# Three of eight table groups summed by TensorE with a matrix of ones, and the weights loaded in four parts

## What was changed

Groups 1, 3 and 5 lie transposed in memory, two rows' 64 numbers over the 128 partitions. For each pair TensorE multiplies the 128x128 block with a 128x2 matrix of ones and zeros, 16 products a group, between the one-hot products; ScalarE copies the sums out of PSUM two tiles later. The first weight is loaded in three parts instead of one, ident and select ahead of it. A medium piece waits for its own slot alone. The quotients of the medium ids are computed ahead of the first `low_bits`, and the first pick stands ahead of the first sum of gathered rows. The pieces are 26, 24, 24, 24 rows for 25, 25, 24, 24. The `T` kind of pieces, `SUMS_EARLY`, `TSUMS` and `BEFORE_W` are in the code and unused.

```diff
+TURNED = {1: (10, 12), 3: (15, 17), 5: (21, 23)}
-PIECES = ((0, 25), (25, 50), (50, 74), (74, 98))
+PIECES = ((0, 26), (26, 50), (50, 74), (74, 98))
+KINDS = ['VVVA', 'VVVA', 'VVVA', 'VVVA']
+PLACES = (0, 1, 2, 3, 4, 5, 6, 7, 0, 1, 2, 3, 4, 5, 6, 7)
...
@@ block.sync
+            def group_free(g):
+                if g in TURNED:
+                    sp.wait_ge(turned_sum, 1 + list(TURNED).index(g))
+                else:
+                    sp.wait_ge(rows_used, 1 + SUMS_FIRST.index(g))
             for g, (q, n, first, used) in enumerate(GROUPS):
                 if g >= RING:
-                    sp.wait_ge(rows_used, g - RING + 1)
+                    group_free(g - RING)
...
+            def load_piece(n):
+                slot = PLACES[n]
+                before = max((b for b in range(n) if PLACES[b] == slot), default=None)
+                if before is None and slot < IN_LOW:
+                    for ring in range(slot * SLOT // (R * DIM), min(RING, -(-(slot + 1) * SLOT // (R * DIM)))):
+                        group_free(NG - RING + ring)
+                elif before is None:
+                    sp.wait_ge(w_lo_ready, min(NZ + 1, -(-(slot - IN_LOW + 1) * SLOT // (2 * H1))))
...
             sp.wait_ge(quot_ready, 1)
-            sp.dma_start(stage[:, 0:KC * H1], w1).then_inc(ld_w, 16)
-            sp.dma_start(stage[:, KC * H1:KC * H1 + H1 // P * H2], w2).then_inc(ld_w, 16)
             sp.dma_start(ident[:, :], c_ident).then_inc(ld_ident, 16)
             sp.dma_start(select_w[:, :, :], c_select).then_inc(ld_select, 16)
+            for k in range(NZ):
+                sp.dma_start(stage[:, 2 * k * H1:2 * (k + 1) * H1], w1[:, 2 * k * H1:2 * (k + 1) * H1]
+                             ).then_inc(ld_w[k], 16)
...
+            sp.dma_start(stage[:, KC * H1:KC * H1 + H1 // P * H2], w2).then_inc(ld_w[NZ], 16)
...
-            sp.wait_ge(rows_used, NG)
-            for n in range(NM * NP):
-                if n == IN_LOW:
-                    sp.wait_ge(w_lo_ready, NZ + 1)
...
@@ block.scalar, after the one-hot tile `at`
+                    for i, (group, places) in enumerate(TURNED.items()):
+                        if places[1] == at:
+                            act.wait_ge(turned_sum, i + 1)
+                            here = slice(group * R, (group + 1) * R)
+                            used = GROUPS[group][-1]
+                            nc.scalar.activation(small_sums[0:used, here], ps[0:used, B_GROUP, here],
+                                                 ACT.Copy).then_inc(turned_used, 1)
...
-            act.wait_ge(ld_w, 16 * NW)
             for k in range(NZ - 1):
+                act.wait_ge(ld_w[k], 16)
...
@@ block.vector
             for g in range(NG):
-                sum_group(g)
+                if g not in TURNED:
+                    sum_group(g)
-                if g == 2:
+                if g == LOW_BITS_AT:
                     dve.wait_ge(ld_ids_s, 16)
                     dve.wait_ge(ld_pow2, 16)
+                    medium_low()
                     low_bits(0)
...
+            pick(0, slice(0, TPC), X)
             sum_gathered(0)
-            pick(0, slice(0, TPC), X)
             cut_step_sums(0)
-            medium_low()
...
@@ block.tensor
+            def sum_turned_group(i, group):
+                used = GROUPS[group][-1]
+                pe.wait_ge(ld_rows[group], 16)
+                pe.wait_ge(ones_made, 1)
+                if i:
+                    pe.wait_ge(turned_used, i)
+                for r in range(0, R, 2):
+                    ins = nc.tensor.matmul(ps[0:used, B_GROUP, group * R + r:group * R + r + 2],
+                                           rows[:, group % RING, r * DIM:r * DIM + used], ones_2[:, :],
+                                           start=True, stop=True)
+                ins.then_inc(turned_sum, 1)
...
                 nc.tensor.matmul(ps[0:used, at % HOT_BANKS, :], onehot_w[0:QK, g, 0:used],
                                  quot[:, b * 512:(b + 1) * 512], start=True, stop=True).then_inc(bcast_ready, 1)
+                for i, (group, places) in enumerate(TURNED.items()):
+                    if places[0] == at:
+                        sum_turned_group(i, group)
```

More of the change, by code:

```diff
@@ L33 @@
 LOADED = [-(-g[-1] // 16) * 16 for g in GROUPS]
+TURNED = {1: (10, 12), 3: (15, 17), 5: (21, 23)}
+LOW_BITS_AT = 2
+SUMS_FIRST = [g for g in range(NG) if g not in TURNED]
 MEDIUM = [f for f, v in enumerate(VOCABS) if v == 12500]
@@ L50 @@
 XCOLS = NBLOCK * R
-PIECES = ((0, 25), (25, 50), (50, 74), (74, 98))
-NP, NPV = len(PIECES), len(PIECES) - 1
-ACT_ROWS = range(*PIECES[-1])
-MRING = 8
+PIECES = ((0, 26), (26, 50), (50, 74), (74, 98))
+NP = len(PIECES)
+KINDS = ['VVVA', 'VVVA', 'VVVA', 'VVVA']
+NPIECE = NM * NP
 IN_LOW = 6
+PLACES = (0, 1, 2, 3, 4, 5, 6, 7, 0, 1, 2, 3, 4, 5, 6, 7)
 SLOT = PIECES[0][1] * DIM
+BEFORE_W = 0
+SUMS_EARLY = 0
 SUMS = [(1, 2, 1, 0), (2, 2, 0, 0), (2, 4, 0, 0), (0, 0, 0, 0), (0, 0, 0, 0), (0, 0, 0, 0), (0, 0, 0, 0)]
-ROWS = [(0, 0, 12, 12, 20),
-        (0, 32, 0, 24, 0), (0, 0, 0, 0, 0), (0, 0, 0, 0, 0), (0, 0, 0, 0, 0), (0, 0, 0, 0, 0), (0, 0, 0, 0, 0)]
+TSUMS_EARLY = 0
+TSUMS = [0, 0, 0, 0, 0, 0, 0]
+ROWS = [(0, 0, 12, 12, 20), (0, 32, 0, 24, 0), (0, 0, 0, 0, 0), (0, 0, 0, 0, 0), (0, 0, 0, 0, 0), (0, 0, 0, 0, 0), (0, 0, 0, 0, 0)]
+CUTS = [(0, 5), (1, 5), (2, 5), (3, 5)]
 LOOK_UP = [(0, 3), (0, 3), (3, 5), (1, 3), (3, 5), (3, 5), (0, 3)]
@@ L142, in arranged_pairs, with pieces_of, rows_of @@
     return row, slots
+def pieces_of(kind, end=NPIECE):
+    return [n for n in range(end) if KINDS[n // NP][n % NP] == kind]
+def rows_of(kind, end=NPIECE):
+    return [(n, r) for n in pieces_of(kind, end) for r in range(*PIECES[n % NP])]
 def dense(c):
@@ L172, in sem, with piece_rows @@
             return ctx.enter_context(nc.semaphore(name))
-        def piece_rows(m, piece, lo, hi):
-            slot = (m * NP + piece) % MRING
+        def piece_rows(n, lo, hi):
+            slot = PLACES[n]
             place, at = (low, slot * SLOT) if slot < IN_LOW else (stage, (slot - IN_LOW) * SLOT)
-            at += (lo - PIECES[piece][0]) * DIM
+            at += (lo - PIECES[n % NP][0]) * DIM
             return place[:, at:at + (hi - lo) * DIM]
@@ L188, in tower @@
         ident = sb("ident", [P, P], bf16)
+        ones_2 = sb("ones_2", [P, 2], fp32)
         low = sb("low", [P, IN_LOW * SLOT], fp32)
@@ L242, in tower @@
         B_Y = B_H2
+        B_GROUP, B_MEDIUM = 7, 6
         COL_BANK = [B_COL, B_ROW, B_COL]
@@ L260, in tower @@
         ld_small_w = sem("ld_small_w")
-        ld_w = sem("ld_w")
+        ld_w = [sem(f"ld_w{k}") for k in range(4)]
         quot_clear = sem("quot_clear")
         sums_clear = sem("sums_clear")
+        ones_made = sem("ones_made")
+        turned_sum = sem("turned_sum")
+        turned_used = sem("turned_used")
         prep = sem("prep")
@@ L273, in tower @@
         med_rows = sem("med_rows")
+        med_turned = sem("med_turned")
+        med_taken = sem("med_taken")
         blocks_ready = sem("blocks_ready")
@@ L305, in tower @@
         NSW = 4
-        NW = 2
         block = ctx.enter_context(nc.Block())
@@ L314, in _ @@
             sp.dma_start(onehot_w[:, :, :], c_onehot).then_inc(ld_onehot, 16)
+            def group_free(g):
[3 more added lines that the diff above has]
+                    sp.wait_ge(rows_used, 1 + SUMS_FIRST.index(g))
             for g, (q, n, first, used) in enumerate(GROUPS):
                 if g >= RING:
-                    sp.wait_ge(rows_used, g - RING + 1)
-                sp.dma_start(rows[0:LOADED[g], g % RING, :], group_rows[g, 0:LOADED[g], :]).then_inc(ld_rows[g], 16)
+                    group_free(g - RING)
+                full = P if g in TURNED else LOADED[g]
+                sp.dma_start(rows[0:full, g % RING, :], group_rows[g, 0:full, :]).then_inc(ld_rows[g], 16)
@@ new lines, in load_piece @@
+            def load_piece(n):
+                slot = PLACES[n]
+                before = max((b for b in range(n) if PLACES[b] == slot), default=None)
[4 more added lines that the diff above has]
+                    sp.wait_ge(w_lo_ready, min(NZ + 1, -(-(slot - IN_LOW + 1) * SLOT // (2 * H1))))
+                else:
+                    kind = KINDS[before // NP][before % NP]
+                    if kind == "V":
+                        sp.wait_ge(med_used, len(pieces_of(kind, before + 1)))
+                    elif kind == "A":
+                        sp.wait_ge(med_rows, len(rows_of(kind, before + 1)))
+                    else:
+                        sp.wait_ge(med_turned, len(pieces_of(kind, before + 1)))
+                m, piece = divmod(n, NP)
+                lo, hi = PIECES[piece]
+                sp.dma_start(piece_rows(n, lo, hi), medium[m, :, lo * DIM:hi * DIM]).then_inc(ld_med[n], 16)
@@ L319, in _ @@
+            for n in range(BEFORE_W):
+                load_piece(n)
             sp.wait_ge(quot_ready, 1)
```

(149 more changed lines are left out.)

## The computation

```python
e = jnp.stack([tbl_f[ids[:, f]] for f in range(39)], axis=1)   # (2048, 39, 64)
s = jnp.sum(e, axis=-1)
z = s[:, _ROW] * s[:, _COL]                                    # 741 pairs
h = jnp.concatenate([z, dense_ctx], axis=1)
h = jnp.maximum(h @ W_top1 + b_top1, 0.0)                      # 757 -> 512
h = jnp.maximum(h @ W_top2 + b_top2, 0.0)                      # 512 -> 256
y = h @ W_top3
```

## The kernel as it stood

| | before |
|---|---|
| profiled execution, time / span | 216.56 / 214.8 us |
| TensorE matmul / VectorE / ScalarE / GpSimd busy | 161.5 / 162.3 / 90.5 / 138.4 us |
| ScalarE makes the one-hot tables (L385) | 10.65 to 29.13 us, x32 |
| quotients of the medium ids (L580 to L584), VectorE | 44.17 to the next start at 45.00 us |
| granted TensorE clock, 14 to 18 / 20 to 32 us | 1.00 / 0.50 |
| traffic, 14 to 16 / 20 to 22 / 26 to 29 us | 422 / 414 / 307 GB/s |
| medium pieces (L341): issues | six from 32.8 us, ten from 62.9 us |

### One profiled run, no edit

The page is one execution under the profiler, slowest core; times in us unless marked ns, Lnnn a source line. Parts: engine busy times, 40 slices in busy tenths (PEclk is TensorE's granted clock), DMA queues, the critical chain, the costliest instruction groups (busy, mean ns, idle before and its releaser), DMA issues.

```text
span 214.8 us, 3862 instructions
## 1 busy us (share of the span) xinstructions
PE 161.5 (75%) x1446; PEld 143.7 (67%) x1446; DVE 162.3 (76%) x333; ACT 90.5 (42%) x329; POOL 138.4 (64%) x144
## 2 busy tenths in 40 slices
PE   0198953071599294897896998899889899987994
PEld 0032143051599193896896897899779799986993
DVE  3989986799999589799978888558768858954320
ACT  2099941511383958793214232431352143134121
POOL 4977777777777777777777777777777777100000
PEclk9997558555569859999999999999999999999998
DMA  5999999991129998111111111111111111000000
GB/s 164 408 425 417 347 363 324 413 384 31 31 40 385 417 419 351 34 29 24 24 35 25 28 24 30 28 24 29 29 27 26 28 31 24 15 0 0 4 0 0
DMA packets 10052, 29.20 MB, mean 136 GB/s; under 512 B 3953, under 2 KB 4209, under 8 KB 8881
## 3 DMA queue, kind: packets, MB, share of 16 engines
q1 hardware_dynamic: 4930, 24.02, 29.1%
q0 software_dynamic: 4480, 4.60, 9.7%
q10 hardware_dynamic: 624, 0.35, 0.6%
HBM read 28.95 MB, written 0.01 MB: 135 GB/s over the span
## 4 chain that ended last, share of the span: by engine, by line
PE 47%; DVE 18%; POOL 11%; DMA 8%; ACT 8%; issue 7%; DVEq 0%
PE ps L850 29%; POOL grows L359 11%; PE ps L870 5%; DVE sums L693 4%; DMA stage<-medium 4%; DVE ps L624 4%; PE ps L795 4%; ACT stage L398 3%; DMA grows<-gathered,ids_g 3%; PE ps L879 3%; DVE ps L662 2%; PE ps L837 2%; PE ps L803 2%; DVE z_lo L672 1%; ACT mhot L392 1%
## 5 line engine op out<-in xcount | busy, mean ns | idle before, releaser
L359 POOL DMA_INDIRECT grows<-gathered,ids_g x140 | 138.2, 987 | 44.8 <-issue 42.4
L850 PE MATMUL ps<-z_hi,w_hi 128*128 128x256 f32 x192 | 57.2, 298 | 0.1
L850 PE MATMUL ps<-z_lo,w_hi 128*128 128x256 f32 x192 | 55.4, 288 | 0.0
L850 PE MATMUL ps<-z_hi,w_lo 128*128 128x256 f32 x192 | 55.2, 288 | 0.0
L850 PEld LDWEIGHTS ps<-z_hi,w_hi 128*128 128x128 f32 x192 | 37.9, 197 | 0.3 <-DVE z_lo L672 0.2
L850 PEld LDWEIGHTS ps<-z_lo,w_hi 128*128 128x128 f32 x192 | 37.9, 197 | 0.0
L850 PEld LDWEIGHTS ps<-z_hi,w_lo 128*128 128x128 f32 x192 | 37.8, 197 | 0.0
L624 DVE COPY_PREDICATED ps<-bits,ps 128x352 f32<-128x352 int32 (+25 forms) x75 | 31.7, 422 | 5.0 <-PE ps L795 2.7
L795 PE MATMUL ps<-blocks,hot 128*128 128x128 bf16 (+2 forms) x384 | 25.9, 233 | 11.2 <-DVE s_raw L636 4.6
L795 PEld LDWEIGHTS ps<-blocks,hot 128*128 128x128 bf16 (+2 forms) x384 | 24.3, 110 | 12.4 <-DVE s_raw L636 5.0
L775 PE MATMUL ps<-quot,onehot_w 96*128 96x512 f16 (+2 forms) x32 | 15.3, 584 | 11.0 <-DVE quot L510 10.0
(11 more groups left out here) (75 smaller groups left out, 249.3 us busy)
## 6 DMA issues: line engine op xcount, KB each, us to landing
low<-group_rows SPq DMA_DIRECT2D x7, 1024.0 KB, 10.2
low<-medium SPq DMA_DIRECT2D x8, 800.0 KB, 11.0
low<-medium SPq DMA_DIRECT2D x4, 768.0 KB, 12.4
stage<-medium SPq DMA_DIRECT2D x4, 768.0 KB, 7.6
grows<-gathered,ids_g POOLq DMA_INDIRECT x140, 2.5
stage<-w SPq DMA_DIRECT2D x1, 1536.0 KB, 12.3
low<-group_rows SPq DMA_DIRECT2D x1, 640.0 KB, 9.9
stage<-w SPq DMA_DIRECT2D x1, 512.0 KB, 15.3
```

Source lines behind the costliest of these rows:

```text
L359: nc.gpsimd.indirect_dma_start(out=grows[:, c % SLOTS, t, j, :], out_offset=None, in_=gathered[j], in_offset=bass.IndirectOffsetOnAxis(ap= ...
L850: ins = nc.tensor.matmul(ps[:, B_H1 + m // 2, m % 2 * CHUNK:(m % 2 + 1) * CHUNK], w[0:n, kc, to], v[0:n, kc, :], start=kc == 0 and m % 2 = ...
```

## Measured

The kernel now needs 4.2% more time.

The changed kernel took 227.72 us (median of 4 runs, 224.57 to 228.69) against 216.94 us before, a ratio of 1.0417 with a 95% interval of 1.0327 to 1.0507: slower. The ratio is formed from the shorter two of the four executions (224.57 and 227.37 us); the profiled one is the longest, 228.69 us for a span of 226.9 us, so the 12 us that its trace loses stand for some 9 us in the ratio.

A forecast was written before the change was run, and what follows sets the result against it. Loads and, behind them, VectorE bound the kernel up to the first lookup; gains of 3.4 us stood against 9.5 us of partly hidden TensorE work, with the full clock weighed a little higher: 214.5 us, range 212.0 to 219.5.

The forecast's parts named there:

- the price of a product: New TensorE sums beside the one-hot tables: 16 products (32 records) take 3.2 us a group, 9.5 us in all.
- the full clock: Case for the new TensorE sums: one-hot tables end near 32.6, still ahead of the second lookup; weighed a little higher.
- The bad case: Sums run at half clock, hold up the lookup by 5 us; the earlier medium piece gives back 1.9: 219.5 us.
- six buffers: Six banks, while ScalarE builds the one-hot tables, hide part of each group's new TensorE work; no size given.
- little to win on VectorE: Before the first lookup, three VectorE sums fewer (2.28 us each) shorten the stage by little; the last waits for its load.
- order on VectorE: Around the first lookup's end, picking first gains 0.7 us and quotient operations moved forward another 0.8.
- the earlier medium piece: In step 1, one 768 KB piece may go after two weight remainders instead of all, gaining 1.9 us.
- The bound by the gathers: At the kernel's end, the last gather's 1.6 us of slack and 2.6 us more limit the gain to about 4 us.

## Review

### Why the prediction was wrong

It forecast 214.5 us, in a range of 212.0 to 219.5, and gave slower by over 2% a chance of 0.12. The kernel took 227.7 us.

**The main cause.** The 48 products that sum the transposed groups take TensorE 6.62, 6.79 and 6.21 us a group, 19.6 us in all, in program order between the products that feed the one-hot tables. The tables end at 46.2 us for 29.1, and the first lookup, which needs all of them, 13.1 us later. With one product a group in place of sixteen (the other rows' sums left out), and all loads, waits and copies kept, the kernel took 214.8 us; with no group transposed, 215.2 us, and with one, 217.1 us (a single run).

**The step that failed: the price of a product.** An fp32 product is two records in the trace. The prediction took eight records of the third layer in 0.79 us as the price, which gives 3.2 us a group, and weighed the full clock a little higher without naming a reason. Measured was 0.19 to 0.21 us a record (6.62, 6.79 and 6.21 us for 32), at the lower clock, in all three groups. The third layer's 0.099 us was a price of the upper level, 2.4 GHz; this stage of the changed kernel ran at 1.2 GHz. With 28 wide products put on TensorE ahead of the stage the kernel took 224.4 us: its first group began at the upper level and took 4.15 us, and the clock fell within it, so the other two took the 6.79 and 6.21 us of the lower one. Rows of the kernel before, the one-hot products of 512 columns:

```profile
10.03 6.94 PE L775 MATMUL ps<-quot,onehot_w 96*128 96x512 f16 x16 [10.03 <-DVE quot L510]
17.13 0.39 PE L775 MATMUL ps<-quot,onehot_w 96*128 96x512 f16 x1 [0.17 <-ACT hot L385]
```

They started 0.43 us apart from 10 us to about 15 us. That is the pace of the lower level: with the wide products put ahead, five one-hot products took 2.15 us from 17.71 us on, at a granted clock of 0.50. The Trainium skill, "TensorE: Matmul & The Clock Gate", section "Part 1: The HAM clock gate", states 426.7 ns from start to start at 512 columns for the lower level; the trace agrees with 0.43. So the lower price could be read where the first turned group was to start. From about 15 to 18.6 us the kernel before was indeed at the upper level (the product at 17.13 us lasts 0.39 us, those from 18.86 us on 0.61), and then it fell, while TensorE stood idle for 0.17 to 0.19 us ahead of each product. The granted clock of the profile didn't tell the two stretches apart: it said 1.00 from the start to 18.6 us in the kernel before, and until past 51 us in the changed one, where the records kept the lower pace all the way to the first lookup's end at 50.9 us. The same section of the Trainium skill warns that the clock's events in a trace have been unreliable; here it is the reading ahead of the first change of the clock that the pace contradicts.

**The bad case was put too low.** It had one group at 3.2 and two at 5.5 us (twice 3.2 would have been 6.3), tables near 39 us and a time of 219.5. With 6.6 us each for all three and little hidden, they ended at 46.2: each group cost the tables 5.7 us on average (17.06 / 3, a stage start 0.46 us later included). The prediction counted on six buffers that hide part of each group. ScalarE's idle spells of 4.9, 5.9 and 5.2 us before it resumed show that 0.9 to 1.7 us of each was hidden (6.62, 6.79 and 6.21 less these): the buffers are full only when TensorE has run ahead, and at 0.43 us a product against ScalarE's 0.58 it gets little ahead in the five or six products between two groups (worked out from these rows, not tried).

**What was right: little to win on VectorE.** With the products almost free, three VectorE sums fewer moved the first pick by 0.8 us and the time by 0.4 us, within the spread. The five sums that were left waited 6.4 us for their loads, where all eight had waited 1.0: what VectorE saved in work it spent waiting.

**What was right: order on VectorE.** The prediction gave 0.7 us to picking before the gathered sums and 0.8 us to the quotients moved ahead. With these two, the new order of loads and the medium pieces kept, and no group transposed, VectorE's first step began 1.76 us earlier and the kernel was 0.8% faster than before (ratio 0.9921, interval 0.9891 to 0.9952). How the 1.76 us divide among them was not tried.

**What failed beside it: the earlier medium piece.** It was priced at 1.9 us, a piece at 400 GB/s. In the kernel with no group transposed ScalarE still waited 2.75 us for the last piece (2.11 before). The row ahead of that transfer in the chain of the kernel before says why:

```profile
77.05 0.96 ACT stage L398 x8
...
78.02 9.24 DMA stage<-medium
```

The last piece is issued only when ScalarE has summed the rows in the slot that it takes. It was issued 1.8 us earlier only because everything was; one piece fewer in the burst ahead goes with 0.8 us less from issue to landing. None of that 0.8 us reached the end of the profiled execution, in which TensorE's clock was at the lower level from 84 to 88 us, on the chain, so its worth with the clock kept stays open.

**The bound by the gathers** (about 4 us at most, by the last gather) was not put to the test by the changed kernel, which was 12 us behind it. With no group transposed, the last gather is issued at 182.2 and should land, with the 2.5 us of before, 0.3 us or so ahead of its sum at 185.9 (182.2 + 0.94 + 2.5 = 185.6): the slack of 1.6 us is nearly used up at 0.8% gain. The gathers hold VectorE up earlier, too, which the prediction didn't see: VectorE waits for gathered rows until about 66 us, 1.61 us with no group transposed and 3.02 us with one product a group. In the latter the rows landed 5.8 us after they were issued, beside the burst of medium pieces, where 2.6 us is the median.

### What to carry to other kernels

Price a product from rows of the stage into which it goes, by the start-to-start time of the records there and not by a later stage or the granted clock of the profile. With a table as the stationary side, a product cost here about as much for two moved columns as for 32, so sixteen narrow ones cost sixteen times one; before moving a reduction to an engine "with idle time", ask what that engine feeds in program order, and how far ahead of its consumer it really is. And a wait named in the chain is shortened only by what sets its start: follow the last transfer to its issue before pricing fewer bytes ahead of it.

### What the runs showed of the hardware

An fp32 product with a 128x128 stationary operand is two records, and its price hardly depends on the columns moved: at 1.2 GHz a record took 0.21 us for two columns (32 in 6.62 us) and 0.21 us for 32 (two from 18.22 to 18.64 us in the kernel with one product a group, at a granted clock of 0.50). At 2.4 GHz it was some 0.11 us for two columns and 0.099 us for one, in the third layer. In the changed kernel bf16 lookups, also with 128 weight columns, and 64 to 128 columns moved, came every 0.097 us at the lower level (48 in 4.66 us, at 46.24 us). The Trainium skill, "TensorE: Matmul & The Clock Gate", section "Weight-path perf modes", states that the compiler turns the fast weight load on for 128 weights where the input isn't FP32. The rows agree in direction, a factor of 2.1; no run isolates it.

A TensorE that is busy without a gap can lose its clock. With 28 wide products ahead, the clock was at 2.4 GHz when the narrow products began at 13.2 us, and at 1.2 GHz from about 16.2 us on, with TensorE's busy time equal to the stretch from 13.2 us on. The clock had risen at about 6 us, behind the wide products that ran from 1.5 us on (the records of 512 columns went from 0.43 to 0.21 us apart). Between 9.7 and 13.2 us TensorE was busy for 2.89 of 3.50 us; what part these gaps had in the fall, and what part the narrow products, no run separates.

The granted clock that the profile shows can stay at 1.00 for a long stretch from the start of a kernel while the records run at half that pace: in the profiled execution of the changed kernel through the lookup that ends at 50.9 us, with 0.43 us from start to start at 512 columns from 10.5 us on. In the first group of the kernel with wide products ahead the two agreed: 0.11 us a record at 1.00, and 0.21 behind the fall to 0.50.
